# SyncE issues its last tiles without waiting for earlier landings, and its branch hint moves behind its last tile's issue

## The edit

The wait for a landing is taken out of the issue of the last ten tiles, with its two constants. SyncE's branch hint is marked after the loop that issues the tiles instead of before `own_rows`; the other engines' hints stay at the head.

```diff
-GATHER_AT, NEAR = UNITS.index((len(PANELS) - 2, 6 * OB, OB)), 3
...
         at_least(sp, tile_used, used)
-        if u >= GATHER_AT:
-            near_slot, _, near_nth, _ = PLACES[u - NEAR]
-            sp.wait_ge(loaded[near_nth][near_slot], LOADED_AT[u - NEAR])
         slab, b = first // OB, first % OB
         sp.dma_start(tile(u), o.slab_v[slab][panel][:, b:b + n, :]).then_inc(loaded[nth][slot], 16)
...
             load_tile(sp, u)
 
+
+        k.hints[sp.engine] = sp.mark_branch_hint_location()
         sp.wait_ge(x1_ready, OB)
         sp.dma_start(k.out_v, o.rest[:]).then_inc(k.first_stored, 16)
...
-    ends = {engine.engine: engine.mark_branch_hint_location() for engine in nc.engines.values()}
+    k.hints = {engine.engine: engine.mark_branch_hint_location() for engine in nc.engines.values() if engine is not nc.sync}
     own_rows(k)
...
-        engine.br_ne(edges_left, 0, "edges_left", "none_left").branch_hint(ends[engine.engine])
+        engine.br_ne(edges_left, 0, "edges_left", "none_left").branch_hint(k.hints[engine.engine])
```

## The computation

```python
# layer 0: h is relu(layernorm(x))
u = par_u[0] * par_u[1] * (diag_u[:, None] * ego_u @ W_u) + ego_u
i = par_i[0] * par_i[1] * (diag_i[:, None] * ego_i @ W_i) + ego_i
e = jnp.concatenate([u, i], axis=0)
h = adj @ (adj.T @ e)
out = (h - mu) * jax.lax.rsqrt(var + LN_EPS) * ln_gamma + ln_beta + res
...
# layer 1: softmax over cos * H, thresholds prune edges, then the pruned H is applied twice
edge_scores = jax.nn.softmax(cos * H / TAU, axis=1)
edge_mask = (edge_scores >= th_edge) & comp_mask[:, None]
H_pruned = H * edge_mask
...
return jax.nn.relu(msg)
```

## Where the time went without the edit

| what | value |
|---|---|
| time, median of 3 | 335.72 us |
| the profiled execution's own time | 338.01 us |
| its span, core 6 (cores: 331.0 to 336.2 us) | 336.2 us |
| TensorE busy | 273.8 us (81%) |
| DMA queue of the tiles | 94.4% of 16 engines' span, 106.49 MB |
| chain that ended last: DMA, TensorE | 56%, 36% |
| median us to landing of a 640 KB tile | 7.6 |
| median us to landing of a 2560 KB tile | 30.7 |
| the store of the result, us to landing | 1.9 |

### One profiled run, no edit

How to read it: one execution, slowest core, us unless ns; L and a number is a source line. 1 busy time by engine, 2 the same in 40 slices (tenths; PEclk the granted TensorE clock), 3 DMA queues, 4 the chain that set the end, 5 groups by cost and what they waited for, 6 DMA issues and landing times.

```text
span 336.2 us, 3362 instructions; the slowest of 8 cores (331.0 to 336.2 us)
## 1 busy us (share of the span) xinstructions
PE 273.8 (81%) x1431; PEld 129.3 (38%) x1431; DVE 74.5 (22%) x149; ACT 43.5 (13%) x99; POOL 2.5 (1%) x15
## 2 busy tenths in 40 slices
PE   0579899998999765789777776998775999998973
PEld 0446444443533221253222225433221445556643
DVE  4631776617025000000600000052000006000003
ACT  1305211101500000060000003300000421000001
POOL 2000000000000000000000000000000000000000
PEclk9999999997999999799999896999998999999995
DMA  7999999999999999999999999999999999979930
GB/s 207 322 336 334 337 324 346 341 335 339 336 341 324 358 341 339 339 348 339 346 346 343 339 349 336 346 334 353 333 341 341 338 347 339 330 268 268 298 99 24
DMA packets 9811, 106.74 MB, mean 318 GB/s; under 512 B 1088, under 2 KB 2368, under 8 KB 4544
## 3 DMA queue, kind: packets, MB, share of 16 engines
q1 hardware_dynamic: 9792, 106.49, 94.4%
HBM read 106.32 MB, written 0.16 MB: 317 GB/s over the span
## 4 chain that ended last, share of the span: by engine, by line
DMA 56%; PE 36%; DVE 4%; ACT 2%; issue 1%; SPq 0%; DVEq 0%; ACTq 0%
DMA own_ring<-slab 53%; PE ps L1926 24%; PE ps L1913 5%; PE ps L1903 3%; DMA own_x<-x_turned 2%; ACT own_turned L1731 1%; PE ps L2006 1%; DVE own_emb L1818 1%; DVE own_h L1816 1%; ACT own_wide L1739 0%; PE ps L1894 0%; PE ps L1940 0%; DVE own_rest L1885 0%; ACT own_h_t L1752 0%; PE ps L1943 0%
## 5 line engine op out<-in xcount | busy, mean ns | idle before, releaser
L1926 PE MATMUL ps<-own_ring,own_emb 128*64 128x512 f32 (+1 forms) x880 | 194.6, 579 | 35.8 <-DMA own_ring<-slab 30.3
L1926 PEld LDWEIGHTS ps<-own_ring,own_emb 128*64 128x64 f32 x880 | 66.2, 141 | 143.1 <-issue 90.7
L1913 PE MATMUL ps<-own_ident,own_ring 128*128 128x128 f32 x200 | 34.4, 321 | 19.5 <-DMA own_ring<-slab 14.3
L1786 DVE COPY own_edge<-ps 128x512 f32<-128x512 f32 (+2 forms) x7 | 3.8, 539 | 201.4 <-PE ps L1940 172.8
L1913 PEld LDWEIGHTS ps<-own_ident,own_ring 128*128 128x128 f32 x200 | 25.5, 161 | 31.8 <-issue 13.6
L1731 ACT ACTIVATE own_turned<-ps 128x512 f32<-128x512 f32 (+1 forms) x55 | 28.8, 556 | 26.9 <-PE ps L1913 26.4
L1739 ACT ACTIVATE own_wide<-ps 128x512 f32<-128x512 f32 (+1 forms) x7 | 3.8, 536 | 205.7 <-PE ps L1926 205.7
L1838 DVE TENSOR_REDUCE own_greatest<-own_turned 128x1 f32<-128x5120 f32 x5 | 27.4, 5477 | 5.4 <-ACT own_turned L1731 5.4
L1954 PE MATMUL ps<-own_turned,own_edge 128*64 128x320 f32 x152 | 26.5, 434 | 0.0
L1954 PEld LDWEIGHTS ps<-own_turned,own_edge 128*64 128x64 f32 x152 | 12.8, 137 | 12.6 <-issue 8.4
L1903 PEld LDWEIGHTS ps<-own_small,own_h_t 64*128 64x128 f32 x80 | 10.5, 205 | 6.8 <-issue 6.8
(11 more groups left out here) (52 smaller groups left out, 50.5 us busy)
## 6 DMA issues: line engine op xcount, KB each, us to landing
own_ring<-slab SPq DMA_DIRECT2D x31, 2560.0 KB, 30.7
own_ring<-slab SPq DMA_DIRECT2D x8, 1280.0 KB, 32.1
own_ring<-slab SPq DMA_DIRECT2D x15, 640.0 KB, 7.6
own_ring<-slab SPq DMA_DIRECT2D x1, 1536.0 KB, 12.5
own_x<-x_turned SPq DMA_DIRECT2D x8, 160.0 KB, 22.2
own_ring<-slab SPq DMA_DIRECT2D x1, 1024.0 KB, 8.1
own_ring<-slab SPq DMA_DIRECT2D x1, 384.0 KB, 6.4
own_ring<-slab SPq DMA_DIRECT2D x1, 256.0 KB, 3.9
```

The lines of the kernel that those rows point to most:

```text
L1913: done = nc.tensor.transpose(k.bank(TURN_BANKS[n % 2], P, m * P), tile(u)[:, at, c:c + P], o.ident[:])
L1926: done = nc.tensor.matmul(k.bank(PANEL_BANK[panel], cols, rows=slice(D * half, D * half + D)), o.emb[:, b, :], tile(u)[:, at, q * cols:(q ...
```

## On the chip

The edit cost 0.55% of the run time.

The changed kernel takes 338.75 us (median of 42 runs, 337.59 to 341.97) against 337.04 us for the kernel before in runs beside it (42 runs, 335.57 to 339.42). The ratio is 1.0055, 95% interval [1.0041, 1.0069]: slower by about 1.85 us (0.0055 x 337.04), or 1.4 to 2.3 us by the interval.

The account below looks back on a forecast made before the run. The prediction took slowest core 6 to be bound by tile landings, then by TensorE once its waits were gone. 335.7 us less 1.2 is 334.5, less 0.3 for the clock gives 334.2 us, range 331.9 to 336.8.

Parts of the forecast that it names:

- the moved hint counts for zero: At the kernel's end: SyncE's branch hides beneath the store's 1.9 us landing, so moving its hint costs at most some tenths.
- The queue stays full: Last ten tiles, issued once slots are free: six 640 KB tiles take 11.8 us instead of 15.05, last landing 3 us earlier.
- the last step: Last three tiles in core 6's chain of landings, taken as 1311 KB in 3.92 us, 334 GB/s.
- Slower by over 0.5%: Whole kernel: the outcome of a time more than 0.5% above the kernel before, given a chance of 0.19.
- The slowest core gains 1 to 1.5 us: Core 6, late tiles: TensorE's 2.9 us of waits shrink until TensorE itself bounds the stretch; 1.2 us counted.
- 0.3 us by the clock: Core 6's last panel: an earlier core may keep the full clock, worth up to 1.7 us, of which 0.3 us counted.
- the gain of 1.5 us: Whole kernel: the forecast's saving, 1.2 us on the slowest core and 0.3 us by the clock, nothing for the hint.

## Afterwards

### Why the prediction was wrong

**The main cause.** The change made the kernel slower by 0.55% (about 1.85 us) because SyncE goes on too late behind its branch on the flag, at the very end: its next instruction comes 3.4 to 3.9 us behind the branch instead of 0.52, a pause of 0.4 us just ahead of the branch is new, and the time from the store's issue to the span's end, called the end below, grows on all eight cores, in the mean from 2.60 to 6.05 us. Either part of the change is enough for that, and the two do not add up. With the waits taken out alone the ratio to the kernel before was 1.0065 and the end 6.0 us; with the hint moved alone 1.0092 and 6.0 us. With ten waits that wait for nothing in place of the old ones, so that the program kept its length, and the hint ahead of its 77th instruction (at the head, or as the 60th), the ratio was 0.995 and the end 2.6 us. With the same ten waits and the hint as the 80th it was 1.0057 and 6.0 us. The sum closes: 3.45 us lost at the end, 1.6 us won by early tiles (0.0049 x 334.25, with an interval from 0.7 to 2.5), leaves 1.8 us, and 1.85 were measured (1.4 to 2.3). That it closes so well is in part luck, given these intervals.

**The mechanism.** In all kernels but the one before a pause of 0.42 to 0.45 us lies between SyncE's 76th and 77th recorded instructions, whatever these instructions are (in the one before a wait for a landing stands there, 1.1 to 2.5 us between the two, and the pause can't be told from it), and an 8 KB fetch on the instruction queue starts 0.8 to 5.3 us behind it. I call this place the edge; that it is the end of a block of SyncE's code is my estimate from that pause, its count and the fetch. In the kernel before it is crossed between the issues of the last tiles; the fetch that follows starts at 317.7 to 320.9 us, and 12 to 16 us later the branch has its next instruction in 0.52 us. Without the ten waits, each an instruction of its own, the edge falls between the assertion on the flag and the branch, and there is no early fetch. With the length kept and a late hint the early fetch is there, but the next instruction comes 3.7 to 4.0 us behind the branch, and the queue has 8 fetches instead of 7: the early one did not spare the later one. With the edge 1.3 us ahead of the branch (four of the ten waits kept, waiting for nothing) it took 1.3 to 2.7 us. So in these kernels SyncE's next instruction came 0.52 us behind the branch only where the edge was 17 us or more ahead of the branch and the hint ahead of the edge.

That the early fetch brings the code behind the branch in the one case and the code next in order in the other is my estimate from these times and counts; no trace names what was fetched. Nor is all of the pause explained: in the changed kernel the fetches behind the branch have ended 1.0 to 1.3 us behind it, and SyncE's next instruction starts another 2.2 to 2.9 us later. What fills that time is open. No kernel without any hint was run.

**Point by point.**

- *"The store needs 1.9 us to land, and SyncE's branch can hide beneath it, so the moved hint counts for zero, at most some tenths."* This is the step that failed. The branch stands behind the barrier and the read of the flag, 1.7 us behind the store's issue before the change and 2.1 after, so the store's 1.9 us have all but passed and nothing is left to hide a pause of 3.4 to 3.9 us. The hint moved alone, with the ten waits kept, made the end 3.35 us longer (2.60 to 5.95 in the mean). In the whole change the hint's place adds nothing, since with the waits alone taken out and the hint at the head the kernel was no faster (ratio 1.0065 against 1.0055).
- *Taking out the waits was costed as a change to the queue alone.* This failed with it. It also made the program ten instructions shorter, which by itself cost 3.8 us between two kernels that differ in nothing else (ratios 1.0065 and 0.995).
- *The queue stays full, and at the rate of the last step, read as three tiles of 1311 KB in 3.92 us or 334 GB/s, the last landing comes some 3 us earlier.* Right in direction, half in size. From 300 to 305 us the rate was 341 GB/s instead of 229, but the last landing came 1.4 us earlier in the mean of the cores (322.45 to 321.03), and on the slowest core 0.3 us. The rate was also misread: in the last step, from 320.18 to 324.10 us, the queue moved only 152 GB/s, at a share of 0.53, since a part of those three tiles had landed before; in the two steps ahead of it 284 and 291. From 300 to 305 us after the change, at a share of 0.99, the queue did reach 341.
- *Slower by over 0.5%: a chance of 0.19.* That is where the ratio of 1.0055 lies, though its interval starts at 1.0041. The tiles are not the reason: TensorE waited 0.9 us for them on core 6 and not the 2.9 us of before.
- *The slowest core gains 1 to 1.5 us, and 0.3 us by the clock, since a core that is through earlier may keep it.* The worth of early tiles, measured with the end intact, was 1.6 us, in the range, but by another way. In the one profiled execution of each, the last panel's 20 products started at 326.3 us on core 6 in both kernels, not earlier, and took 4.40 us before and 2.44 after, at a granted clock of 0.65 and 0.99 in the stretch from 325 to 330 us. That is nearly all of the 1.97 us by which the store came earlier there. In the mean of the eight cores 0.7 us came ahead of these products and 0.4 us from them. Why the clock differed is not shown.
- *334.2 us, from 331.9 to 336.8.* It was reckoned from 335.72 us for the kernel before, whose median over 42 runs is 337.04 us. Even without that shift the sum had the wrong sign, since it held the gain of 1.5 us and not the loss of 3.45.

### What to carry to other kernels

Before code is taken out of an engine's program ahead of a branch, or a branch hint is moved, look at the tail: the time from the last store's issue to the span's end (here 2.6 us before the change, 5.9 to 6.3 us after), and on each engine the time from the branch to the next instruction (SyncE 0.52 us, then 3.4 to 3.9; ScalarE 0.5 us in both). In the three kernels here with the short end the hint stood ahead of SyncE's 77th instruction, and the edge 17 us or more ahead of the branch. An edge 0.4 us ahead of the branch gave an end of 5.9 to 6.3 us, one 1.3 us ahead 3.6 to 5.0 us, and a hint behind the edge 5.9 to 6.1 us.

What to try on another kernel that shows such a tail is what was measured here: ten waits that wait for nothing, put ahead of the branch, made a ratio of 0.995 out of 1.0065. The other way round, ten such instructions less on SyncE, which had 13.0 us of waiting ahead of the store in the kernel before, cost 3.8 us.

### What the runs showed of the hardware that was not expected

- With the edge 0.4 us ahead of the branch, or the hint behind the edge, SyncE's next instruction came 3.4 to 4.0 us behind the branch; with the edge 17 us or more ahead and the hint ahead of it, 0.52 us on every core.
- The edge shows as a pause of 0.4 us in SyncE's own stream. The 8 KB fetch started 1.7 to 5.3 us behind it in the kernels where the queue of the tiles was at work there, and 0.8 to 0.9 us behind it in the changed kernel and 1.1 to 1.5 us in the one with four waits, where the tiles had all landed.
- One engine with no work left set the end of the whole program: after the change the other engines were through the same branch in 0.4 to 0.6 us and stood in the barrier for over 3 us, until SyncE came.
